# A two-product form for three steps of a chunked GRU, and range maxima placed elsewhere

## What was changed

- In steps 14 to 16 a gate of the own states is two products: high by high, and the low part of the state by a blended weight. With d = 2^-6 the blended weight is `w_hi + (1 + 1/d) w_lo`, the low part is `(1 + d) h - h_hi`, the seed of the sum is scaled by 1 + d and the gate's scale is divided by it. The products of R and Z with the high part come first, then R's with the low part, the past candidate, and Z's with the low part; that of the candidate comes behind the fill of Z.
- VectorE makes the blended weights of R, Z and C in steps 1 to 3, two halves in each step, in space that is idle then (`y`, a slot of the ring).
- Of the maxima that VectorE took in steps 1 to 4 and 12 to 27, the two of the input and the first two of the weights are taken while the weights are loaded, seven of the weights in steps 4, 13, 21, 23, 25, 26 and 27, and the four of the past inputs in steps 17, 18, 19 and 22 as before. Steps 12, 14, 15, 16, 20 and 24 have none.
- The last five half weights are told by the sum of their squares, made on ScalarE in steps 18, 19, 21, 22 and 23. At the end two more small comparisons turn these into flags.

```diff
@@ -44,8 +44,12 @@
 assert OWN_WARM % PROP == 1 and PAST_WARM % PROP == 1 and STEPS % PROP == 1
-FULL_FROM, PASS_FULL_FROM = 14, 12
-assert FULL_FROM % PROP == 2 and PASS_FULL_FROM % PROP == 0 and PASS_FULL_FROM < FULL_FROM
+LOW_FROM, PASS_LOW_FROM = 14, 12
+THREE_FROM = 17
+assert LOW_FROM % PROP >= 2 and THREE_FROM % PROP == 1 and PASS_LOW_FROM % PROP == 0 and PASS_LOW_FROM < LOW_FROM
+POOL_KEEPS_TO = LOW_FROM
+BLEND_SHIFT = 2.0 ** 6
+BLEND = 1.0 + 1.0 / BLEND_SHIFT
 QUADS = STEPS // PROP + 1
@@ -93,26 +97,29 @@
+BLEND_ORDER = [H_BLOCK + R, H_BLOCK + Z, H_BLOCK + C]
 W_ORDER = [Z, C, R, P_BLOCK, H_BLOCK + R, H_BLOCK + Z, H_BLOCK + C]
 W_PIECES, PAST_PIECES, OWN_PIECES = 2 * W_BLOCKS, PAST_PARTS, OWN_PARTS
-PEAKS = W_PIECES + OWN_PIECES + PAST_PIECES + 1
-
-
-PEAK_STEPS = [1, 2, 3, 4, PASS_FULL_FROM] + list(range(PASS_FULL_FROM + 1, LAST))
-PAST_PEAKS = [17, 18, 19, 22]
-assert len(PEAK_STEPS) == PEAKS - 1 and len(PAST_PEAKS) == PAST_PIECES
+BLENDS_AT = {n: [(BLEND_ORDER[n - 1], half) for half in range(2)] for n in (1, 2, 3)}
+EARLY_W_PEAKS = 2
+W_PEAK_STEPS = [4, 13, 21, 23, 25, 26, 27]
+PAST_PEAK_STEPS = [17, 18, 19, 22]
+SQUARE_STEPS = [18, 19, 21, 22, 23]
+W_PEAKS, SQUARES = EARLY_W_PEAKS + len(W_PEAK_STEPS), len(SQUARE_STEPS)
+PEAKS = OWN_PIECES + W_PEAKS + PAST_PIECES + 1
+assert W_PEAKS + SQUARES == W_PIECES and len(PAST_PEAK_STEPS) == PAST_PIECES
 SPLIT_AHEAD = 2
 LOWS = OWN_PIECES + W_PIECES
-RANGES = PEAKS + LOWS
+RANGES = PEAKS + SQUARES + LOWS
 PASSES = 1 + 1 + RANGES
-TALLIES = 3
+TALLIES, FLAGS = 3, 5
 STORES = [(0, PROP), (PROP, OWN_LEN - 1), (OWN_LEN - 1, OWN_LEN)]
@@ -166,9 +173,17 @@
         y = sb("y", [P, OWN_LEN, KT, CHUNKS])
+
+        def blends_in(store):
+            return store.bitcast(F16).rearrange("p (b k n) -> p b k n", b=2, k=KT)
+
+        y_blends, ring_blends = blends_in(y[:].rearrange("p t k c -> p (t k c)")), blends_in(ring[:, 0, :])
+        w_blend = {H_BLOCK + R: y_blends[:, 0], H_BLOCK + Z: y_blends[:, 1], H_BLOCK + C: ring_blends[:, 0]}
+        squared = ring[:, 1, 0:BLOCK // 2].rearrange("p (k n) -> p k n", k=HALF)
         y_part = sb("y_part", [P, KT, CHUNKS])
         peaks, ranges = sb("peaks", [P, PEAKS]), sb("ranges", [P, RANGES])
+        squares = sb("squares", [P, SQUARES])
         ones, low_flags, tally = sb("ones", [P, P], F16), sb("low_flags", [P, LOWS], F16), sb("tally", [P, TALLIES], F16)
...
@@ -239,15 +255,31 @@
-            return n + 1 >= FULL_FROM or n % PROP == 0 and n >= PASS_FULL_FROM
+            return n + 1 >= LOW_FROM or n % PROP == 0 and n >= PASS_LOW_FROM
+
+        def blends(n):
+
+            return LOW_FROM <= n < THREE_FROM
+
+        def blends_after(n):
+
+            return n % PROP != 0 and blends(n + 1)
+
+        def scale_of(blended):
+
+            return BLEND if blended else 1.0
+
+        def blends_to(b):
+
+            return 2 * (BLEND_ORDER.index(b) + 1)
-            return sum(step_lows(i) + (after_prop(i) and i >= FULL_FROM) for i in range(1, n + 1))
+            return sum(step_lows(i) + (after_prop(i) and i >= LOW_FROM) for i in range(1, n + 1))
-            return lows_after(n - 1) + (after_prop(n) and n >= FULL_FROM)
+            return lows_after(n - 1) + (after_prop(n) and n >= LOW_FROM)
...
@@ -445,7 +477,7 @@
                 act.wait_ge(own_summed[g], n)
-                nc.scalar.activation(dst[:], own_sums[g], func, scale=1.0 / SUM_SCALE).then_inc(own_done[g], 1)
+                nc.scalar.activation(dst[:], own_sums[g], func, scale=1.0 / (SUM_SCALE * scale_of(blends(n)))).then_inc(own_done[g], 1)
@@ -488,7 +520,7 @@
                 phase, first = own_at(n)
-                nc.scalar.activation(own_sums[g], x_sums[:, g, phase, :, first:first + OWN], ACT.Copy).then_inc(seeded[g], 1)
+                nc.scalar.activation(own_sums[g], x_sums[:, g, phase, :, first:first + OWN], ACT.Copy, scale=scale_of(blends(n))).then_inc(seeded[g], 1)
@@ -496,6 +528,13 @@
                 nc.scalar.activation(dst[:], x_sums[:, g, phase, :, first:first + OWN], func, scale=1.0 / SUM_SCALE).then_inc(own_done[g], 1)
+
+            def square(i):
+
+                b, half = divmod(W_PEAKS + i, 2)
+                act.wait_ge(w_lo_ready, lows_to(H_BLOCK + C))
+                act.wait_ge(square_ready, i) if i else None
+                nc.scalar.activation(squared, w_hi[:, b, half * HALF:(half + 1) * HALF], ACT.Square, accum_out=squares[:, i:i + 1]).then_inc(square_ready, 1)
@@ -605,6 +644,8 @@
                         seed_pass(1, j)
+                if n in SQUARE_STEPS:
+                    square(SQUARE_STEPS.index(n))
             past_gate(C, past_cand, ACT.Tanh, LAST)
@@ -630,6 +671,12 @@
                 nc.vector.scalar_tensor_tensor(w_lo[:, b, some], staged(arrival("w", b))[:, some], W_SCALE, w_hi[:, b, some], ALU.mult, ALU.subtract).then_inc(w_lo_ready, 1)
+
+            def blend_w(b, half):
+
+                dve.wait_ge(w_lo_ready, lows_to(b) - 1 + half)
+                some = slice(half * HALF, (half + 1) * HALF)
+                nc.vector.scalar_tensor_tensor(w_blend[b][:, some], w_lo[:, b, some], BLEND_SHIFT + 1.0, w_hi[:, b, some], ALU.mult, ALU.add).then_inc(w_blend_ready, 1)
@@ -667,28 +714,37 @@
-            def piece(i):
-
-                if i < OWN_PIECES:
-                    return x_hi[:, i * OWN_FOLD:(i + 1) * OWN_FOLD], AX.XYZ
-                i -= OWN_PIECES
-                if i < W_PIECES:
-                    return w_hi[:, i // 2, i % 2 * HALF:(i % 2 + 1) * HALF, :], AX.XY
-                n = i - W_PIECES
-                return past_hi[:, n * PAST_FOLD:(n + 1) * PAST_FOLD], AX.XYZ
-
-            def peak(i):
-                src, axes = piece(i)
+            def peak(i, src, axes):
                 nc.vector.tensor_reduce(peaks[:, i:i + 1], src, axes, ALU.max, apply_absolute_value=True).then_inc(peak_ready, 1)
+
+            def x_peak(i):
+                peak(i, x_hi[:, i * OWN_FOLD:(i + 1) * OWN_FOLD], AX.XYZ)
+
+            def w_peak(i):
+                peak(OWN_PIECES + i, w_hi[:, i // 2, i % 2 * HALF:(i % 2 + 1) * HALF, :], AX.XY)
+
+            def past_peak(i):
+                dve.wait_ge(past_hi_ready, past_highs_to((i + 1) * PAST_FOLD - 1))
+                peak(OWN_PIECES + W_PEAKS + i, past_hi[:, i * PAST_FOLD:(i + 1) * PAST_FOLD], AX.XYZ)
                 nc.vector.tensor_scalar(low_flags[:, 0:OWN_PIECES], peaks[:, 0:OWN_PIECES], X_LEAST, None, ALU.is_ge).then_inc(low_flags_ready, 1)
-                nc.vector.tensor_scalar(low_flags[:, OWN_PIECES:LOWS], peaks[:, OWN_PIECES:LOWS], W_LEAST, None, ALU.is_ge).then_inc(low_flags_ready, 1)
+                nc.vector.tensor_scalar(low_flags[:, OWN_PIECES:OWN_PIECES + W_PEAKS], peaks[:, OWN_PIECES:OWN_PIECES + W_PEAKS], W_LEAST, None, ALU.is_ge).then_inc(low_flags_ready, 1)
                 nc.vector.tensor_scalar(ranges[:, 0:PEAKS], peaks[:], PART_MOST, None, ALU.is_le).then_inc(low_flags_ready, 1)
+
+                dve.wait_ge(square_ready, SQUARES)
+                nc.vector.tensor_scalar(low_flags[:, OWN_PIECES + W_PEAKS:LOWS], squares[:], BLOCK // 2 * W_LEAST ** 2, None, ALU.is_ge).then_inc(low_flags_ready, 1)
+                nc.vector.tensor_scalar(ranges[:, PEAKS:PEAKS + SQUARES], squares[:], PART_MOST ** 2, None, ALU.is_le).then_inc(low_flags_ready, 1)
                 return carry if after_prop(n) else hist[1 - n % 2]
+
+            def low_part(low, whole, high, blended):
+
+                if blended:
+                    return nc.vector.scalar_tensor_tensor(low[:], whole[:], BLEND, high[:], ALU.mult, ALU.subtract)
+                return nc.vector.tensor_tensor(low[:], whole[:], high[:], ALU.subtract)
@@ -696,11 +752,11 @@
                 nc.vector.tensor_tensor(rh_hi[:], r_gate[:], h[:], ALU.mult).then_inc(rh_hi_ready, 1)
-                if n >= FULL_FROM:
+                if n >= LOW_FROM:
                     nc.vector.tensor_tensor(rh[:], r_gate[:], h[:], ALU.mult).then_inc(rh_ready, 1)
                     dve.wait_ge(rh_hi_ready, n)
-                    dve.wait_ge(rh_ready, n - FULL_FROM + 1)
-                    nc.vector.tensor_tensor(rh_lo[:], rh[:], rh_hi[:], ALU.subtract).then_inc(rh_lo_ready, 1)
+                    dve.wait_ge(rh_ready, n - LOW_FROM + 1)
+                    low_part(rh_lo, rh, rh_hi, blends(n)).then_inc(rh_lo_ready, 1)
@@ -727,7 +783,7 @@
                     dve.wait_ge(h_hi_ready, made + 1)
-                    nc.vector.tensor_tensor(h_lo[:], new[:], h_hi[:], ALU.subtract).then_inc(h_lo_ready, 1)
+                    low_part(h_lo, new, h_hi, blends_after(n)).then_inc(h_lo_ready, 1)
...
@@ -812,12 +868,16 @@
             split_w(C, 0)
+            x_peak(0)
             keep(5)
             split_w(C, 1)
+            x_peak(1)
             keep(7)
             split_w(R, 0)
+            w_peak(0)
             keep(9)
             split_w(R, 1)
+            w_peak(1)
             keep(11)
...
@@ -858,25 +917,25 @@
                     past_reset(n)
-                if n in PAST_PEAKS:
```

(77 more changed lines are left out.)

## What the kernel has to compute

```python
def step(h, inp):
    x_t, prop = inp
    comb = jnp.concatenate([x_t, h], axis=-1)
    z = jax.nn.sigmoid(comb @ Wz + bz)
    r = jax.nn.sigmoid(comb @ Wr + br)
    comb2 = jnp.concatenate([x_t, r * h], axis=-1)
    h_cand = jnp.tanh(comb2 @ Wh + bh)
    h_new = (1.0 - z) * h + z * h_cand
    h_next = jnp.where(prop, jnp.tanh(h_new @ Wp + bp), h_new)
    return (h_next, h_new)
_, ys = jax.lax.scan(step, h0, (xs, do_prop))
x = x + ys      # ys with the batch in front again
```

## Baseline

| | |
|---|---|
| time before, median of 3 runs | 238.46 us (237.9 to 238.63) |
| profiled execution, its own time | 238.85 us |
| span of its slowest core (all cores 234.4 to 237.0) | 237.0 us |
| TensorE (PE) busy | 216.9 us, 92% |
| VectorE (DVE) busy | 184.6 us, 78% |
| ScalarE (ACT) busy | 154.1 us, 65% |
| GpSimd (POOL) busy | 32.3 us, 14% |
| chain that ended last | PE 70%, DVE 9%, DMA 8%, ACT 4% |

### Its profile

One profiled execution on the slowest core, in us unless ns is written; L12 is line 12 of the kernel. 1 busy time (PEld: TensorE's weight loads), 2 busy tenths in 40 slices (PEclk: granted clock), 3 DMA queues, 4 the chain that ended last, 5 costly groups with the idle time before them and its releaser, 6 DMA issues.

```text
span 237.0 us, 13084 instructions; the slowest of 8 cores (234.4 to 237.0 us)
## 1 busy us (share of the span) xinstructions
PE 216.9 (92%) x5852; PEld 205.3 (87%) x5852; DVE 184.6 (78%) x418; ACT 154.1 (65%) x385; POOL 32.3 (14%) x47
## 2 busy tenths in 40 slices
PE   2399979999989998999999999999999999889894
PEld 1178768889989998899899989999999999889893
DVE  0466569868997887889866876988878887888886
ACT  3465787567778886987865764775547656476641
POOL 0000000021222222243100000000013321133110
PEclk9999999999999999999999999999999999999999
DMA  5999999100000000000000000000000000200020
GB/s 97 225 279 337 329 325 317 75 4 3 3 3 6 3 6 4 4 6 3 6 3 6 4 3 6 3 6 3 7 3 4 6 3 6 93 6 3 3 73 22
DMA packets 5529, 13.57 MB, mean 57 GB/s; under 512 B 608, under 2 KB 3808, under 8 KB 4704
## 3 DMA queue, kind: packets, MB, share of 16 engines
q1 hardware_dynamic: 5184, 12.70, 17.4%
q10 hardware_dynamic: 288, 0.01, 0.1%
HBM read 11.66 MB, written 1.05 MB: 54 GB/s over the span
## 4 chain that ended last, share of the span: by engine, by line
PE 70%; DVE 9%; DMA 8%; ACT 4%; SPq 4%; issue 4%; DVEq 0%
PE own_bank L967 36%; PE past_bank L967 27%; DMA ring<-x_past_in 8%; PE spare L967 2%; SPq L373 2%; DVE peaks L682 2%; PE spare L1077 2%; PE spare L1083 2%; PE spare L1080 2%; DVE h_hi L720 1%; DVE taken L714 1%; ACT cand L448 1%; SPq L386 1%; SPq L375 1%; ACT w_store L437 1%
## 5 line engine op out<-in xcount | busy, mean ns | idle before, releaser
L967 PE MATMUL own_bank<-h_hi,w_store 128*128 128x65 f16 x1392 | 51.3, 193 | 4.1 <-DVE h_hi L751 1.6
L967 PEld LDWEIGHTS own_bank<-h_hi,w_store 128*128 128x128 f16 x1392 | 46.2, 97 | 5.5 <-issue 5.3
L967 PE MATMUL past_bank<-past_hi,w_store 128*128 128x64 f16 (+2 forms) x1008 | 46.2, 200 | 0.5 <-issue 0.4
L967 PEld LDWEIGHTS past_bank<-past_hi,w_store 128*128 128x128 f16 x1008 | 39.8, 98 | 0.8 <-issue 0.7
L491 ACT ACTIVATE own_bank<-x_sums 128x260 f32<-128x260 f32 x84 | 32.4, 392 | 4.4 <-DVE x_sums L643 2.4
L967 PE MATMUL past_bank<-past_h,w_store 128*128 128x64 f16 x912 | 34.3, 194 | 0.3
L967 PEld LDWEIGHTS past_bank<-past_h,w_store 128*128 128x128 f16 x912 | 30.3, 98 | 0.8 <-issue 0.4
L967 PE MATMUL own_bank<-rh_hi,w_store 128*128 128x65 f16 x688 | 25.4, 193 | 0.7 <-DVE rh_hi L698 0.5
L967 PEld LDWEIGHTS own_bank<-rh_hi,w_store 128*128 128x128 f16 x688 | 23.0, 97 | 1.4 <-issue 1.2
L448 ACT ACTIVATE cand<-own_bank 128x260 f32<-128x260 f32 x28 | 10.8, 385 | 18.0 <-PE own_bank L967 18.0
L411 POOL TENSOR_TENSOR past_zh<-past_z,past_h 128x256 f32<-128x256 f32 x13 | 8.8, 678 | 95.7 <-ACT past_z L459 95.7
(11 more groups left out here) (100 smaller groups left out, 376.9 us busy)
## 6 DMA issues: line engine op xcount, KB each, us to landing
ring<-w_in SPq DMA_DIRECT2D x6, 1024.0 KB, 14.5
ring<-x_past_in SPq DMA_DIRECT2D x4, 780.0 KB, 11.5
ring<-w_in SPq DMA_DIRECT2D x4, 256.0 KB, 8.1
x_own<-x_own_in SPq DMA_DIRECT2D x2, 272.0 KB, 7.6
x_own<-x_own_in SPq DMA_DIRECT2D x1, 544.0 KB, 7.9
out<-y SPq DMA_DIRECT2D x1, 512.0 KB, 3.3
out<-y SPq DMA_DIRECT2D x1, 384.0 KB, 3.4
out<-y SPq DMA_DIRECT2D x1, 128.0 KB, 1.7
```

What stands on the lines that cost most here:

```text
L967: return nc.tensor.matmul(dst, weights, v, start=False, stop=True, skip_group_check=True)
```

## Forecast, written ahead of the run

TensorE was taken to bound the kernel from step 14 on. Two products 3.1 + passed-state maxima 1.4 - blends 2.2 - loading maxima 0.3 = 2.0 us gained, so 236.4 us, range 234.4 to 238.6.

## Timing with the edit

Slower: a run takes 1.2% more time than it did.

The kernel after takes 240.95 us (median, 240.67 to 242.13) beside 238.55 us (237.9 to 238.64) for the kernel before on the same chip. The ratio is 1.0123, 95% interval 1.0096 to 1.0149: it is 1.2% slower.

The account below looks back on a forecast made before the run.

Parts of the forecast that it names:

- The blend's price: Steps 1 to 3, VectorE: a pass of 1024 elements with two operands takes 1.2 us.
- the 0.2 us for the kept sums behind them: Behind the blend passes of steps 1 to 3: 0.2 us lost for the kept sums, within the 2.2 us.
- the price of the swap of one maximum for two passes in each of three steps: Steps 1 to 3: 0.45, 0.4 and 1.15 us lost, with 0.2 for the kept sums: 2.2 us lost.
- the two products: Steps 14 to 16, TensorE: nine groups or 4.3 us removed, 1.2 us back as waits, net gain 3.1 us.
- The wait behind step 16: End of step 16: only two groups (0.96 us) queued behind the candidate, so TensorE waits 0.7 us.
- the maxima taken from in front of the passed states: Steps 16, 20 and 24: maxima leave VectorE; of three waits totalling 1.6 us, 1.4 us gained.
- the squares: Squares on ScalarE fall where the next gate has slack: cost nothing.
- the maxima in loading: Loading: four maxima delay the kept sums by up to 1.2 us, mostly absorbed by a later transfer wait: 0.3 us lost.

## Looking back

### Why the prediction was wrong

**The main cause.** The forecast was 2.0 us gained, and the kernel lost 2.4 us. The cause is the six passes on VectorE that make the blended weights in steps 1 to 3, two behind each step and ahead of the next step's reset state. With them left out and all else of the change kept, the kernel took 0.9947 of the time before; with them 1.0123. They cost 3.9 us in those steps: from the new state of step 1 to the state that step 5 begins with (the "passed" state, behind the extra product and tanh), 19.34 us became 23.28. On the cores whose clock then fell it was 1.4 to 1.5 us more. The prediction gave them 2.2 us.

**The blend's price was read where GpSimd was idle.** The prediction took 1.2 us for a pass, from the loading stage. In steps 1 to 3 GpSimd works for the past states. A pair of passes took 2.8 to 3.1 us beside it and 2.35 us without it; GpSimd's subtraction went from 0.67 to 1.53 us and more. With GpSimd's work in these steps cut to a few columns the same stretch took 21.6 us, 2.3 above the kernel before, so GpSimd beside the passes accounts for the other 1.7. The 2.2 us of the prediction were thus right as a total for a VectorE undisturbed; by step it was 0.5, 0.7 and 1.0 us where 0.45, 0.4 and 1.15 were forecast, and the 0.2 us for the kept sums behind them did not show, so part of that agreement is luck. The Trainium skill, SBUF — State Buffer, section "Who interferes with whom", says that a VectorE instruction with two SBUF inputs contends with a GpSimd instruction that reads SBUF, as an exclusive lock held for the whole instruction, and that `tensor_reduce` on trn2 never does. The traces agree. Where GpSimd's subtraction began just behind the start of the first pass (step 1) it lasted about that pass and half a microsecond more (1.72 us), one pass of the pair stayed at 1.22 us and the other took 1.69; and beside the maximum in the kernel before it stayed at 0.68 us. On one core GpSimd did not get its turn between the passes: the pair was not stretched (2.35 us), GpSimd's operation lasted 3.53 us, and TensorE's wait behind it was 0.35 us in place of 0.83. The timeline of that core (core 4 of the kernel after), VectorE's line and GpSimd's:

```profile
52.42 2.35 DVE L679 SCALAR_TENSOR_TENSOR y<-w_store 128x1024 f16<-128x1024 f16 x2
...
52.45 3.53 POOL L445 TENSOR_TENSOR past_kept<-past_zh,past_h 128x256 f32<-128x256 f32 x1
```

So the step that failed is the price of the swap of one maximum for two passes in each of three steps: the added pass was taken as one more of equal kind, where a maximum has one input and a blend two. It was given 2.2 us and took 3.9, and 5.4 on the cores whose clock fell.

**The clock was left out.** With two passes a step TensorE waited 0.8, 1.0 and 2.2 us for the reset states of steps 2, 3 and 4 and was busy for 4.7 of the 7 us from 62 to 69 on core 0. On four of eight cores of the profiled execution the granted clock then fell to 1.2 GHz for a part of the next few us, and the passed state of step 5 came 1.4 to 1.5 us later than on the others. With one pass a step (longest wait 1.06 us) or with GpSimd idle (1.72 us) no core's mean clock was under 0.996 in any of the 5 and 9 executions compared; in each of the four executions of the kernel after, two to four cores were at 0.989 to 0.993. The Trainium skill, TensorE: Matmul & The Clock Gate, section "What's actually happening", calls the full clock something that recent activity holds, between the same two levels; the trace agrees that the drop follows the idlest stretch of the steps, though the wait was the same on cores where it didn't come. What decides between cores was not tried. As the slowest core ends the kernel, the fall mostly sets the time: in three of the four executions the slowest core was one at 0.989 to 0.993. The kernel before is not quite free of it: in one of 13 executions on another chip one core was at 0.991, and that execution took 239.13 us beside a median of 237.06.

**Right: the two products.** Taking one of three products from each gate of steps 14 to 16 was forecast to remove 4.3 us and to give 1.2 back as waits, 3.1 net. With this part alone the stretch of steps 14 to 16 took 22.76 in place of 25.8 us, 3.0 less, and the kernel 0.9896 of the time before (0.9872 to 0.992). The wait behind step 16 was 0.64 us, forecast 0.7.

**Too high: the maxima taken from in front of the passed states.** 1.4 us were forecast, from three waits of TensorE for these states, 1.6 us together. The passed state of step 21 did come 0.8 us earlier, but TensorE then still had its fills to finish, and only 0.5 us were gained by the new state of step 21; at step 17 it was 0.2 to 0.3 us, and at step 25 nothing, where the wait of 0.7 us stayed. Some 0.7 us in all. At step 25 the maximum had not been what the state waited for. In the kernel before (core 5) it ended at 203.22, about 0.1 us behind ScalarE's `prop`, from which VectorE makes the state, and from the new state of step 24 to the passed state took 3.54 us with the maximum and without it:

```profile
202.01 1.21 DVE L682 TENSOR_REDUCE peaks<-w_store 128x1 f32<-128x1024 f16 x1
...
202.71 0.39 ACT L472 ACTIVATE prop<-spare 128x260 f32<-128x260 f32 x1 [0.65 <-PE spare L967]
...
203.84 1.13 PE L967 MATMUL own_bank<-h_hi,w_store 128*128 128x65 f16 x32 [0.70 <-DVE h_hi L751]
```

**Too low: the squares.** They were given nothing, as the next gate was said to have slack. The one of step 21 stands behind two more seeds on ScalarE and holds the next gate back: from the new state of step 21 to that of step 22 it took 7.25 in place of 6.66 us, 0.6 more. With it moved to step 15 that went, and 0.35 us came back there.

**Too low, by how much is open: the maxima in loading.** 0.3 us were forecast. In the trace 0.4 us are lost near 42 us on every core, and up to 1.0 us near 22 us on some, where a kept sum (input products that VectorE empties out of TensorE's bank) comes late. Moving them out of loading gave the 0.4 back in the trace, and a time (1.0103 of before) that is not told apart from that of the kernel after. But the change without its blend passes was 1.2 us slower than the two products alone, on the same chip, with equal time from the first new state to the last (176.7 and 176.8 us), which hints at about 1 us lost in loading.

On the cores whose clock fell the misses are 3.2 us for the blends, 0.7 for the maxima in front of the passed states, 0.6 for the squares and 0.1 or more for loading: 4.6 us, where forecast and measurement lie 4.4 apart.

### What to carry to other kernels

Price an added operation from rows in which the same neighbours are at work: here three exchanges of a one-input maximum for two two-input passes cost 2.3 us by their own length and 1.7 us by GpSimd beside them. Work in front of an operation that the matrix engine waits for is free only up to the slack: the first pass of each step cost 0.2 us on average, the second 1.1. And where an added wait makes TensorE idle for a few us in a busy kernel, look at the granted clock of every core, as the fall cost another 1.4 to 1.5 us here on the cores that it met, and the slowest core sets the time.

### What the runs showed of the hardware that was not expected

- A VectorE pass with two SBUF inputs (1024 fp16 elements a partition) took 1.22 us alone and up to 1.69 us beside GpSimd's operations, and GpSimd's subtraction 1.53 to 3.53 us in place of 0.67.
- Which of the two gave way was not the same on every core: with GpSimd's operation begun 0.03 us behind the first pass on two cores, one pair of passes took 2.83 us and the other 2.35.
- The clock's fall came on two to four cores of eight in each execution of the kernel after. In the profiled one the waits of 1.0 and 2.2 us were the same on all eight cores, and the fall cost 1.4 to 1.5 us on each of four; in the two other profiled kernels with both passes and GpSimd at work it met two cores each and cost 0.9 to 1.5 us.
